# A vision tower: the expert weights move to ten 16 KB buffers, the expert loop is written out

## The diff under test

The two rings become one ring of chunks. A chunk is a quarter of a group (2 MB, 16 KB in each partition); nine lie in `w_ring` and a tenth in `r_z`, and chunk q goes to buffer q modulo ten. Four chunks are loaded at the start instead of three quarters of a group, five more when the scores are done, and the tenth after the attention. A refill waits for the matmuls that used its buffer, and for nothing else. The copy by GpSimd and the copies into `stage` go; the matmuls read the merged tokens where they lie (`mT`). The biases of all experts are loaded once, in three transfers with the table that selects a group's row. The loops are written out. The scratch that is kept for dynamic DMA is set to 1 KB.

```diff
-SLOTS = 2 * GE
-W1N, W2N = 2 * HID, 8 * D
+CHUNK = GE * HID
+PARTS = 4
+NCHUNK = NG * PARTS
+NBUF = 10
+EARLY = 4
...
-        w1_ring = sb("w1_ring", [128, SLOTS, W1N])
-        w2_ring = sb("w2_ring", [128, SLOTS, W2N])
...
+        w_ring = sb("w_ring", [128, NBUF - 1, CHUNK])
+        scr = w_ring[:, EARLY:NBUF - 1, :].rearrange("p a n -> p (a n)")
+        scr1, scr2 = scr[:, 0:10240], scr[:, 10240:20480]
...
+        chunk = [w_ring[:, k, :] for k in range(NBUF - 1)] + [r_z[:, 0:CHUNK]]
...
...
+            def load(q):
+                e, part, k = GE * (q // PARTS), q % PARTS, q % NBUF
+                if part < 2:
+                    src = w1[e:e + GE, 0:D, :].rearrange("e (p c) h -> c p e h", c=2)[part]
+                else:
+                    src = w2[e:e + GE, 0:HID, :].rearrange("e (p i k) d -> i p e (k d)", i=2, k=4)[part - 2]
+                sp.dma_start(chunk[k].rearrange("p (e n) -> p e n", e=GE), src).then_inc(s_buf[k], 16)
+            for q in range(EARLY):
+                load(q)
             sp.wait_ge(s_sc, 2 * NT)
-            for load in (load_w1, load_w2):
-                for c in range(2):
-                    load(0, 0, c, SCRATCH, GE)
-                for c in range(2):
-                    load(GE, 1, c)
+            for q in range(EARLY, NBUF - 1):
+                load(q)
             sp.wait_ge(s_zz, 2 * B)
             sp.dma_start(hi_flat[:, B * S:B * S + SELS], sel).then_inc(s_sel, 16)
             sp.wait_ge(s_otm, 2 * NM)
-            for g in range(2):
-                load_b1(GE * g, g)
-                load_b2(GE * g, g)
-            sp.wait_ge(s_oo, 2 * NM)
-            sp.dma_start(ahead, w1[SLOTS:SLOTS + GE, 0:D, :].rearrange("e (p c) h -> c p e h", c=2)[0]).then_inc(s_ahead, 16)
-            def refill(it, g, paced=False, last=False):
-                e = it * SLOTS + GE * g
-                sp.wait_ge(s_hid, 4 * it + 2 * g - 2 + HID0)
-                if paced:
-                    sp.wait_ge(s_w2[1 - g][1], 16 * (it - 1 + g) + FIRST[1 - g])
-                load_w1(e, g, 1)
-                sp.wait_ge(s_w2a, 2 * it + g - 1)
-                if paced:
-                    sp.wait_ge(s_w1[g][0], 16 * it + FIRST[g])
-                load_b2(e, g)
-                load_w2(e, g, 0)
-                sp.wait_ge(s_o, 2 * it + g - 1 + O0)
-                if paced:
-                    sp.wait_ge(s_w1[g][1], 16 * it + FIRST[g])
-                load_w2(e, g, 1)
-                if last:
-                    return
-                sp.wait_ge(s_w1a, 2 * it + g)
-                if paced:
-                    sp.wait_ge(s_w2[g][0], 16 * it + FIRST[g])
-                load_b1(e + GE, 1 - g)
-                load_w1(e + GE, 1 - g, 0)
-            sp.wait_ge(s_w1a, 1)
-            load_b1(SLOTS, 0)
-            with sp.Fori(1, NG // 2 - 1) as it:
-                for g in range(2):
-                    refill(it, g)
-            for g in range(2):
-                refill(NG // 2 - 1, g, paced=True, last=(g == 1))
+            sp.dma_start(bias1, w1[:, D:D + 1, :].rearrange("e a h -> (e a) h")).then_inc(s_bias, 16)
+            sp.dma_start(bias2, w2[:, HID:HID + 1, :].rearrange("e a h -> (e a) h")).then_inc(s_bias, 16)
+            sp.dma_start(sel_sb, pick).then_inc(s_bias, 16)
+            load(NBUF - 1)
+            for q in range(NBUF, NCHUNK):
+                gr, part = (q - NBUF) // PARTS, (q - NBUF) % PARTS
+                if part == 0:
+                    sp.wait_ge(s_w1a, gr + 1)
+                elif part == 1:
+                    sp.wait_ge(s_hid, 2 * gr + 2)
+                elif part == 2:
+                    sp.wait_ge(s_w2a, gr + 1)
+                else:
+                    sp.wait_ge(s_o, gr + 1)
+                load(q)
...
-            pool.wait_ge(s_ahead, 16)
-            pool.wait_ge(s_w1a, 1)
-            for j in range(GE):
-                pool.tensor_copy(w1_ring[:, j, 0:HID], ahead[:, j, :]).then_inc(s_w1[0][0], 16 // GE)
...
-            def bias(it, g):
-                pe.wait_ge(s_b1[g], 16 * it + 16)
+            def bias(gr):
+                if gr == 0:
+                    pe.wait_ge(s_bias, 48)
                 for n in range(2):
-                    mm(bank[n][:, :], sel_sb[:, :], rows1[:, g, n * 512:(n + 1) * 512], start=True, stop=False,
-                       skip_group_check=True)
+                    mm(bank[n][:, :], sel_sb[:, 128 * gr:128 * (gr + 1)], bias1[:, n * 512:(n + 1) * 512], start=True,
+                       stop=False, skip_group_check=True)
...
-            keep_warm(9, 7)
+            keep_warm(3, 7)
...
-            def group(it, g, turn=None):
-                if turn == 6:
+            def wait_chunk(q):
+                pe.wait_ge(s_buf[q % NBUF], 16 * (q // NBUF + 1))
+            def group(gr):
+                if gr == 0:
+                    pe.wait_ge(s_mte, 4)
+                    pe.wait_ge(s_pool1, 2)
+                if gr == 6:
+                    pe.wait_ge(s_sel, 16)
...
-                pe.wait_ge(s_stage, 2 * it + g + 1)
                 for c in range(2):
-                    pe.wait_ge(s_w1[g][c], 16 * it + FIRST[g])
+                    q = PARTS * gr + c
+                    wait_chunk(q)
                     for n in range(2):
                         for j in range(GE):
-                            last = mm(bank[n][32 * j:32 * j + 32, :], stage[:, g, c, j, :],
-                                      w1_ring[:, GE * g + j, c * HID + n * 512:c * HID + (n + 1) * 512],
+                            last = mm(bank[n][32 * j:32 * j + 32, :], mT[:, c, GE * gr + j, :],
+                                      chunk[q % NBUF][:, j * HID + n * 512:j * HID + (n + 1) * 512],
                                       start=False, stop=(c == 1), skip_group_check=True)
...
-                pe.wait_ge(s_b2[g], 16 * it + 16)
-                mm(bank[3][:, 0:D], sel_sb[:, :], rows2[:, g, :], start=True, stop=False, skip_group_check=True)
+                mm(bank[3][:, 0:D], sel_sb[:, 128 * gr:128 * (gr + 1)], bias2, start=True, stop=False, skip_group_check=True)
                 for kk in range(2):
-                    pe.wait_ge(s_the, 4 * it + 2 * g + kk + 1 + THE0)
-                    pe.wait_ge(s_w2[g][kk], 16 * it + FIRST[g])
+                    q = PARTS * gr + 2 + kk
+                    pe.wait_ge(s_the, 2 * gr + kk + 1)
+                    wait_chunk(q)
                     for k in range(4 * kk, 4 * kk + 4):
                         for j in range(GE):
                             last = mm(bank[3][32 * j:32 * j + 32, 0:D], hT[:, k, 32 * j:32 * j + 32],
-                                      w2_ring[:, GE * g + j, k * D:(k + 1) * D], start=False, stop=(k == 7),
-                                      skip_group_check=True)
+                                      chunk[q % NBUF][:, j * HID + (k % 4) * D:j * HID + (k % 4 + 1) * D], start=False,
+                                      stop=(k == 7), skip_group_check=True)
                     last.then_inc((s_w2a, s_o)[kk], 1)
...
-                if turn != 7:
-                    bias(it + g, 1 - g)
-            with pe.Fori(0, NG // 2 - 1) as it:
-                for g in range(2):
-                    group(it, g)
-            group(NG // 2 - 1, 0, turn=6)
-            group(NG // 2 - 1, 1, turn=7)
+                if gr != NG - 1:
+                    bias(gr + 1)
+            for gr in range(NG):
+                group(gr)
...
-            def stage_tokens(it, g):
-                dve.wait_ge(s_hid, 4 * it + 2 * g - 2 + HID0)
-                v.tensor_copy(stage[:, g, :, :, :], mT[:, :, bass.ds(it * SLOTS + GE * g, GE), :]).then_inc(s_stage, 1)
...
-                if turn != 7:
-                    stage_tokens(it + g, 1 - g)
...
-    nc = bacc.Bacc("TRN2", target_bir_lowering=False, num_devices=1)
+    nc = bacc.Bacc("TRN2", target_bir_lowering=False, num_devices=1, dynamic_dma_scratch_size=1024)
```

More of the change, by code:

```diff
@@ L44 @@
 NG = E // GE
-SLOTS = 2 * GE
-W1N, W2N = 2 * HID, 8 * D
+CHUNK = GE * HID
[3 more added lines that the diff above has]
+EARLY = 4
 TABLES = 128 + 2 * E + 2 * S + 7
 XROWS = 112
-SELS = 384 + B
-SCRATCH = 3
+SELS = 256 + B
 MAGIC = 12582912.0
@@ L53, with vit_tower @@
 LN_EPS = 1e-5
-HID0, GELU0, THE0, O0, OE0, MOVED0 = 3, 2, 2, 1, 1, 16
-FIRST = (32, 16)
-def vit_tower(nc, x, tokw, tables, posr, wd, wup, wvo, w1, w2, sel, out):
+def vit_tower(nc, x, tokw, tables, posr, wd, wup, wvo, w1, w2, sel, pick, out):
     ctx = ExitStack()
@@ L69, in sems @@
             return [sem(f"{name}{i}") for i in range(n)]
-        w1_ring = sb("w1_ring", [128, SLOTS, W1N])
-        w2_ring = sb("w2_ring", [128, SLOTS, W2N])
-        scr1 = w1_ring[:, SCRATCH:SLOTS, :].rearrange("p a n -> p (a n)")
-        scr2 = w2_ring[:, SCRATCH:SLOTS, :].rearrange("p a n -> p (a n)")
+        w_ring = sb("w_ring", [128, NBUF - 1, CHUNK])
+        scr = w_ring[:, EARLY:NBUF - 1, :].rearrange("p a n -> p (a n)")
+        scr1, scr2 = scr[:, 0:10240], scr[:, 10240:20480]
```

(118 more changed lines are left out.)

## What the kernel has to compute

```python
tok = jnp.take_along_axis(x, flat_idx[:, :, None], axis=1)
tok = tok.reshape(b, K, E, d)
merged = jnp.einsum('bked,bke->bed', tok, vals)
ones = jnp.ones(merged.shape[:-1] + (1,), merged.dtype)
h = jnp.einsum('bei,eih->beh', jnp.concatenate([merged, ones], -1), w1)
h = jax.nn.gelu(h, approximate=False)
o = jnp.einsum('bej,ejo->beo', jnp.concatenate([h, ones], -1), w2)
out_tok = jnp.einsum('beo,bke->bkeo', o, vals).reshape(b, K * E, d)
out = jnp.zeros_like(x).at[jnp.arange(b)[:, None], flat_idx].add(out_tok)
```

## Baseline

| what | before |
|---|---|
| median of 3 runs (lowest to highest) | 324.91 us (324.62 to 326.56) |
| the profiled execution: its time / its span | 324.44 us / 322.7 us |
| mean granted TensorE clock | 0.979 |
| busy share: TensorE, VectorE, ScalarE, GpSimd | 84%, 46%, 24%, 23% |
| DMA: moved, mean rate | 76.53 MB, 237 GB/s |
| chain that ended last: TensorE, DMA, VectorE, SyncE's queue | 31%, 23%, 21%, 12% |
| expert matmuls with w1 (L1063): busy / idle that weights ended | 33.0 us / 11.4 us |
| expert matmuls with w2 (L1089): busy / idle that weights ended | 30.1 us / 4.3 us |

### One profiled run, no edit

One profiled execution on the slowest core, in us unless ns is written; L12 is line 12 of the kernel. 1 busy time (PEld: TensorE's weight loads), 2 busy tenths in 40 slices (PEclk: granted clock), 3 DMA queues, 4 the chain that ended last, 5 costly groups with the idle time before them and its releaser, 6 DMA issues.

```text
span 322.7 us, 5972 instructions
## 1 busy us (share of the span) xinstructions
PE 270.0 (84%) x2396; PEld 165.7 (51%) x2396; DVE 146.9 (46%) x391; ACT 76.2 (24%) x148; POOL 73.7 (23%) x81
## 2 busy tenths in 40 slices
PE   0299889998998999999897998989966568689974
PEld 0298655665666666555576544354414144254442
DVE  4798979985997653285374221010201002210013
ACT  3537565114112445432301301011010010010100
POOL 4050347956998112030000600000000000000000
PEclk9999999999999989999999999999979979989999
DMA  7999900000000005997070189999999999999953
GB/s 200 386 330 403 371 6 0 2 0 3 3 0 2 0 2 203 416 404 308 10 263 5 40 315 376 405 388 397 395 386 407 402 395 371 366 386 408 406 214 114
DMA packets 20679, 76.53 MB, mean 237 GB/s; under 512 B 1904, under 2 KB 2832, under 8 KB 20400
## 3 DMA queue, kind: packets, MB, share of 16 engines
q1 hardware_dynamic: 19248, 75.75, 62.3%
q10 hardware_dynamic: 1408, 0.47, 0.6%
HBM read 74.83 MB, written 0.92 MB: 235 GB/s over the span
## 4 chain that ended last, share of the span: by engine, by line
PE 31%; DMA 23%; DVE 21%; SPq 12%; ACT 5%; issue 4%; ACTq 3%; POOL 0%; DVEq 0%; POOLq 0%
DMA w_ring<-in_w 20%; PE bank L829 6%; PE bank L768 4%; SPq L275 3%; PE bank L843 3%; SPq L262 3%; PE bank L1089 3%; SPq L272 3%; DVE w_ring L1237 3%; DMA tab<-in_tables 3%; PE bank L820 3%; SPq L267 2%; ACTq L1481 2%; PE bank L787 2%; ACTq L629 2%
## 5 line engine op out<-in xcount | busy, mean ns | idle before, releaser
L690 PEld LDWEIGHTS bank<-tab 128*128 128x128 f32 x358 | 45.8, 207 | 13.2 <-issue 12.2
L690 PE MATMUL bank<-tab 128*128 128x128 f32 x358 | 49.0, 295 | 2.4 <-DVE small L1168 1.7
L1453 DVE COPY r_p<-bank 128x512 f32<-128x512 f32 x16 | 11.1, 691 | 82.1 <-PE bank L1080 82.1
L1063 PE MATMUL bank<-w_ring,r_av 128*32 128x512 f32 x256 | 33.0, 648 | 11.5 <-DMA w_ring<-in_w 11.4
L673 ACT ACTIVATE r_p<-bank 128x512 f32<-128x512 f32 x16 | 9.1, 596 | 113.5 <-PE bank L1063 113.5
L1089 PE MATMUL bank<-w_ring,r_p 128*32 128x256 f32 x512 | 30.1, 381 | 4.3 <-DMA w_ring<-in_w 4.3
L1089 PEld LDWEIGHTS bank<-w_ring,r_p 128*32 128x32 f32 x512 | 16.0, 109 | 17.2 <-issue 8.7
L1063 PEld LDWEIGHTS bank<-w_ring,r_av 128*32 128x32 f32 x256 | 7.5, 113 | 32.5 <-issue 19.8
L1237 DVE TENSOR_TENSOR w_ring<-bank,tab 128x296 f32<-128x296 f32 x48 | 20.2, 457 | 5.8 <-PE bank L768 5.5
L768 PE MATMUL bank<-w_ring 128*64 128x296 f32 x128 | 19.4, 423 | 2.3 <-ACT ckv_dup L494 1.3
L829 PE MATMUL bank<-r_ot,r_av 128*128 128x296 f32 x64 | 20.0, 438 | 0.5 <-ACT r_ot L538 0.5
(11 more groups left out here) (156 smaller groups left out, 380.9 us busy)
## 6 DMA issues: line engine op xcount, KB each, us to landing
w_ring<-in_w SPq DMA_DIRECT2D x27, 2048.0 KB, 17.3
w_ring<-in_w SPq DMA_DIRECT2D x4, 1536.0 KB, 28.5
w_ring<-in_x SPq DMA_DIRECT2D x4, 672.0 KB, 10.8
w_ring<-in_w SPq DMA_DIRECT2D x4, 512.0 KB, 10.3
r_z<-in_w SPq DMA_DIRECT2D x1, 2048.0 KB, 8.3
w_ring<-in_wup SPq DMA_DIRECT2D x1, 1536.0 KB, 12.4
r_av<-in_wvo SPq DMA_DIRECT2D x1, 1536.0 KB, 19.3
out<-resid SPq DMA_DIRECT2D x4, 224.0 KB, 2.6
```

The lines of the kernel that those rows point to most:

```text
L690: mm(bank[b][:, 0:128], ident[:, :], ident[:, :], start=True, stop=True)
L1063: last = mm(bank[n][32 * j:32 * j + 32, :], stage[:, g, c, j, :], w1_ring[:, GE * g + j, c * HID + n * 512:c * HID + (n + 1) * 512], start ...
L1453: v.tensor_copy(hT[:, 4 * k:4 * k + 4, :].rearrange("p k n -> p (k n)"), bank[2][:, :]).then_inc(s_the, 1)
```

## Expected

From about 185 us on, weight transfers at about 392 GB/s were taken to bound the kernel. 324.9 - 5.3 - 3 - 0.3 gave about 316.3 us; with 1 us given back, 317.3 us, range 314 to 321.5.

## Measured

New time over old: 0.970, so faster.

The kernel after the change takes 316.09 us (median of 4 runs, 314.08 to 320.62) beside 325.48 us for the kernel before in the same session (4 runs, 324.62 to 326.56). The ratio is 0.970, with a 95% interval of 0.963 to 0.976: 3.0% faster. The profiled execution took 317.42 us, its span is 315.5 us, so it lies 1.3 us above the median of its kernel. Between the two profiled spans 7.2 us went away (322.7 to 315.5 us).

A forecast was written before the change was run, and what follows sets the result against it.

The forecast's parts named there:

- One chunk less to stream, 5.3 us: Expert weight stream: ten chunks in place before refills begin instead of nine, 22 left instead of 23, 5.3 us less.
- The stream starts 3 us earlier: Start of the refills: the first refill, issued at 183.0 us before, would be issued about 3 us earlier.
- The two parts of the sum: First refill: waiting for the first hidden half alone, about 2 us; its matmuls not waiting for the token copy, 1.3 us.
- The stream should not run dry: Start of the weight stream: a second refill can follow the first within 2 us; no separate gain was given.
- One microsecond given back because the last refills are no longer held until earlier ones have landed: End of the weight stream: the old pacing of the last refills goes, so 1 us was added to the forecast time.
- strongest way to a slower kernel: Without pacing the last four chunks land together, about 7 us plus 5.3 us follow, 328.6 us; slower by over 1%: 0.05.
- 0.3 us for the small bias loads and the on-chip copy: Sixteen small bias loads and on-chip copy of the early quarter: at most half a microsecond, 0.3 us in the sum.
- TensorE can follow a shorter stream: TensorE has slack: it waits 11.4 and 4.3 us for weights, 15.7 us in all, so it can keep up.

## Review

### Why the prediction was right in sum, and where its steps missed

The forecast was 317.3 us, between 314 and 321.5 us, with 84% for faster by over 1%. The kernel takes 316.1 us and is 3.0% faster. The main cause is that the stream of expert weights, which sets the end, became shorter: 121.4 us from the first refill to the last landing instead of 129.5 us. Two things did most of it: one chunk less to stream, and a second refill in time. With nine buffers instead of ten, and with the old order of the first two refills (the first waits for both halves of the hidden values, the second for the first half of the matmuls with w2), the changed kernel takes 0.998 of the time before (interval 0.991 to 1.004) and its stream is 129.6 us long. All the rest of the change together lies between 0.9% faster and 0.4% slower.

**One chunk less to stream, 5.3 us: right.** Ten chunks lie in SBUF before the refills begin, where there were nine before. With nine buffers alone the stream is 5.6 us longer and the kernel 5.8 us slower than the changed one (1.8% of the time before, read from two ratios that are each uncertain by 0.7%).

**The stream starts 3 us earlier: missed.** In the profile it started 1.0 us later. The two parts of the sum were there: without the token copy the first expert matmul follows the last copy of the merged tokens after 0.1 us, where it took 1.4 us, and the first refill is issued 2.0 us behind that matmul instead of 3.9 us. What the step overlooked is a load that moved onto the path. The biases of all groups and the table that picks a group's row are three transfers that SyncE issues one behind the other from 159.43 us on, when their buffer comes free, and the bias matmuls of the first group now wait for the last of them. It was issued at 160.27 us and TensorE could go on at 162.69 us. The 1.0 us of standing was the smaller part: the clock then fell, 0.54 granted from 165 to 170 us, and at that level the bias matmuls took 3.7 us instead of 1.9 us and the warming matmuls 4.5 us instead of 2.8 us. The Trainium skill, TensorE: Matmul & The Clock Gate, Part 1, says that the array is throttled by default and that activity releases it. The trace agrees: with TensorE busy throughout at the low level, the clock was back at 1.00 from 170 us on. In the five profiles where TensorE stood 0.95 to 1.1 us for this transfer the clock fell to between 0.54 and 0.77 in one of the stretches 160 to 165 and 165 to 170 us, and in the three where it did not, it was 1.00 in both. With the bias matmuls moved behind other work, the way from the same matmul to the first refill is 19.3 to 19.4 us instead of 23.0 us, against 22.2 us before: then the stream does start 2.8 to 3.0 us earlier, as the forecast had it.

**The stream should not run dry: right for the changed kernel, and a gain that the sum left out.** The kernel before did run dry. It issued one refill at 182.99 us and the next at 189.73 us, when the first was nearly through; the rate fell to 90 and 123 GB/s for two microseconds, about 1.8 us of transfer. With the old order put back alone, the rate falls to 176 GB/s from 191 to 193 us, the stream is 1.6 us longer, the first refill comes 1.7 us later, and the kernel is 1.1% or 3.4 us slower than the changed one (again two ratios, each uncertain by 0.7%). So that the sum of 5.3 and 3 us came out near the result is in part luck, as the second term was made of something else. In the profiles it is 5.6 us for the chunk, 1.6 us for the hole, and about 1 us because the kernel before moved 376 GB/s from 260 to 280 us where the changed one moved 400 GB/s, less 1.0 us at the start. Which edit took away that slower stretch no run shows.

**One microsecond given back because the last refills are no longer held until earlier ones have landed: not borne out.** With that rule put back in the changed kernel, the stream is 121.5 us long instead of 121.4 us, so the stream shows no such cost. The time can't be told from that of the change (0.964 with 0.957 to 0.972, beside 0.970 with 0.963 to 0.976), and so 1 us in it is not excluded. The forecast's strongest way to a slower kernel, that without the rule the last chunks land together and leave matmuls behind the last landing, did not come: the last landing is followed by the same 1.97 us of matmuls and 3.68 us of scatter, and TensorE stood 0.59 us for it.

**0.3 us for the small bias loads and the on-chip copy: not settled.** They are part of the rest that lies between 0.9% faster and 0.4% slower, and gathering the bias loads is what cost the early start in the trace.

**TensorE can follow a shorter stream: right.** Its idle time for weights fell from 15.7 to 5.4 us. The chain of waits now goes over TensorE until about 250 us, and DMA has 11% of it instead of 23%; the end still moves with the stream, as the 5.8 us for one chunk more show.

What stays open: what the wait for the bias loads costs in the time of a run. Moving the bias matmuls shortens the way to the first refill by 3.6 to 3.8 us in the trace, but the time is 0.970 of before with or without it, and 0.968 with warming matmuls added at the end; the intervals overlap. The medians differ by 2.7 us (313.4 and 316.1 us), but they come from different sessions; by the two ratios it is 0.7 us.

### What to carry to other kernels

Where one stream of transfers sets the end, measure it from the first refill to the last landing: that length agreed here within 0.2 us (121.4 to 121.6 us in four kernels whose last landings lie 7 us apart) and showed both causes. Look at its first microseconds for a hole: here the second transfer was issued when the first was nearly through, and the hole closed when the first two refills waited for the earliest buffers. And when small loads are gathered, look at who waits for the last of them.

### What the runs showed of the hardware

A short stand of TensorE can cost more than its length. After 2.10 to 2.40 us of waiting for the last chunk, in four profiles, the last 32 matmuls took 2.4 to 2.7 us instead of 1.9 us and the scatter 4.2 to 4.5 us instead of 3.65 us, and in the lowest stretch of 2 us the granted clock was 0.50 to 0.57. After 0.28 to 0.6 us of waiting, in three profiles, it stayed at 1.00; in one of these eight warming matmuls had filled the wait. The length of the stand alone does not decide it: in the kernel before TensorE stood 1.51 us for the last chunk, and the clock stayed at 1.00 with 1.93 and 3.65 us for the two pieces, where a stand of 1.0 us for the bias transfers was followed by the lower level.

Among small loads the size hardly matters. The three loads of 32 rows in the changed kernel landed 2.1 us (32 KB) and 2.3 to 2.4 us (128 KB) after their issue. The Trainium skill, DMA: Bandwidth & Descriptors, Anatomy of one DMA, gives about 2.0 us of fixed cost for a transfer that GpSimd issues; these were issued by SyncE, and the trace agrees in size.

A transfer of 2 MB landed 24.3 us after its issue in the steady stream of the changed kernel, at 5.3 us of transfer each, so by estimate four to five of them stand in the queue at a time. SyncE's issue instructions took 4.8 to 5.5 us each in that stretch, and a rule that holds each of the last seven refills until the one two ahead has landed left the stream as long (121.5 beside 121.4 us).
